# Random-feature attention: stacking the pieces directly from SBUF to SBUF instead of through DRAM

**Profiler page.** The page is one execution under the profiler, slowest core; times in us unless marked ns, Lnnn a source line. Parts: engine busy times, 40 slices in busy tenths (PEclk is TensorE's granted clock), DMA queues, the critical chain, the costliest instruction groups (busy, mean ns, idle before and its releaser), DMA issues. The chain is left out here.

```text
span 3003.6 us, 49919 instructions
## 1 busy us (share of the span) xinstructions
PE 2733.0 (91%) x16060; PEld 2367.6 (79%) x16062; DVE 1880.5 (63%) x4808; ACT 1060.1 (35%) x1987; POOL 456.9 (15%) x450
## 2 busy tenths in 40 slices
PE   7789999986684799999979999999999999999998
PEld 6678888886463689889857778888888888888887
DVE  5556665655113677777668875766666676666755
ACT  1167766761121343444333322322222222222322
POOL 1223222205344122222100010100001010010100
PEclk8889999995676899999989999999999999999999
DMA  3188888852554756656420000000000000000000
GB/s 117 39 237 246 250 241 240 249 176 65 149 175 126 158 133 152 154 139 155 92 71 1 1 28 0 28 0 14 14 0 28 0 28 0 0 28 0 7 20 27
DMA packets 169932, 269.25 MB, mean 90 GB/s; under 512 B 15394, under 2 KB 131205, under 8 KB 168401
## 3 DMA queue, kind: packets, MB, share of 16 engines
q1 hardware_dynamic: 162641, 259.23, 31.5%
q0 software_dynamic: 7168, 8.51, 0.9%
HBM read 139.36 MB, written 107.36 MB: 82 GB/s over the span
## 5 line engine op out<-in xcount | busy, mean ns | idle before, releaser
L2059 PE MATMUL gm_down<-gm_w,gm_hh 128*125 128x512 f32 x2048 | 722.6, 395 | 4.6 <-DVE gm_hl L69 4.6
L2060 PE MATMUL gm_down<-gm_w,gm_hl 128*125 128x256 f32 x2048 | 575.2, 281 | 0.0
L2059 PEld LDWEIGHTS gm_down<-gm_w,gm_hh 128*125 128x125 f32 x2048 | 379.4, 185 | 102.5 <-DVE gm_hl L69 8.4
L2007 ACT ACTIVATE gm_hid<-gm_up,gm_b 128x500 f32<-128x500 f32 x224 | 151.9, 678 | 692.3 <-PE gm_up L2067 687.2
L2060 PEld LDWEIGHTS gm_down<-gm_w,gm_hl 128*125 128x125 f32 x2048 | 380.7, 186 | 2.8
L69 DVE TENSOR_TENSOR gm_hl<-gm_hid,gm_hh 128x500 fp32r<-128x500 f32 x512 | 347.7, 679 | 32.0 <-ACT gm_hh L1983 14.6
L1906 DVE SCALAR_TENSOR_TENSOR H<-gm_down,gm_gate,H 125x256 f32 (+1 forms) x256 | 120.1, 481 | 328.0 <-PE gm_down L2060 328.0
L65 DVE CAST gm_hh<-gm_hid 128x500 fp32r<-128x500 f32 x480 | 224.5, 468 | 97.2 <-ACT gm_hid L2007 80.2
L1581 ACT ACTIVATE fe_phi<-fe_phi_ps 128x500 f32<-128x500 f32 x256 | 149.8, 586 | 283.8 <-PE fe_phi_ps L1635 283.6
L2067 PE MATMUL gm_up<-gm_xh,gm_w1h 128*128 (+1 forms) x576 | 227.7, 395 | 3.1 <-POOL gm_w1l L69 2.6
L2067 PE MATMUL gm_up<-gm_xl,gm_w1h 128*128 (+1 forms) x576 | 225.1, 391 | 0.0
(11 more groups left out here) (312 smaller groups left out, 5762.9 us busy)
## 6 DMA issues: line engine op xcount, KB each, us to landing
rel_t<-at_ts SPq DMA_DIRECT2D x16, 2048.0 KB, 12.1
fe_stk<-z_pieces SPq DMA_DIRECT2D x16, 2048.0 KB, 16.0
at_bias<-rel_t SPq DMA_DIRECT2D x16, 2000.0 KB, 9.1
rel_t<-at_ts SPq DMA_DIRECT2D x16, 1024.0 KB, 10.0
at_bias<-rel_t SPq DMA_DIRECT2D x16, 1024.0 KB, 6.4
gm_raw<-in_gm_w SPq DMA_DIRECT2D x16, 1024.0 KB, 5.3
rt_wt<-in_rt_w SPq DMA_DIRECT2D x64, 194.0 KB, 2.7
at_qs<-at_qp SPq DMA_DIRECT2D x96, 128.0 KB, 8.1
```

Source lines behind the costliest of these rows:

```text
L2007: nc.scalar.activation(hid[f % 2][:, :], up[f % 4][:, 0:CHUNK], ACT.Relu, bias=b1[:, ds(e, 1), f:f + 1].rearrange("p a f -> p (a f)")).the ...
L2059: nc.tensor.matmul(down[t][0:ROWS, :], hh[:, f, rows], w2[:, f, :, :].rearrange("p a d -> p (a d)"), start=(f == 0), stop=False)
L2060: last = nc.tensor.matmul(down[t][0:ROWS, 0:D], hl[:, f, rows], w2h[:, f, :], start=False, stop=(f == FT - 1))
```

**Timings so far.**

- median of 3 runs: 3005.32 us (2997.29 to 3009.86)
- profiled execution: its own time, its span: 3005.44 us, 3003.6 us
- TensorE matmul busy: 2733.0 us (91%)
- VectorE busy: 1880.5 us (63%)
- ScalarE busy: 1060.1 us (35%)
- GpSimd busy: 456.9 us (15%)
- hardware DMA queue: 259.23 MB, 31.5% of 16 engines
- first and last feature matmul (L1635) start: 992.9 us, 1499.7 us

**Reference program.**

```python
def _L1_attn_ref(x, W_attn, b_attn, W_proj, b_proj, omega):
    def _phi(x, omega):
        m = omega.shape[1]
        proj = jnp.einsum('bhtd,dm->bhtm', x, omega)
        norm_sq_half = 0.5 * jnp.sum(x * x, axis=-1, keepdims=True)
        return jnp.exp(proj - norm_sq_half) / math.sqrt(m)
    B, T, C = x.shape
    nh = N_HEAD
    d_h = C // nh
    qkv = x @ W_attn + b_attn
    q, k, v = jnp.split(qkv, 3, axis=-1)
    ...
    q = q * scale
    k = k * scale
    phi_q = _phi(q, omega)
    phi_k = _phi(k, omega)
    kv = phi_k[..., :, None] * v[..., None, :]
    S = jnp.cumsum(kv, axis=2)
    Z = jnp.cumsum(phi_k, axis=2)
    num = jnp.einsum('bhtm,bhtmd->bhtd', phi_q, S)
    den = jnp.einsum('bhtm,bhtm->bht', phi_q, Z)[..., None] + EPS
    y = num / den
    y = y.transpose(0, 2, 1, 3).reshape(B, T, C)
    return y @ W_proj + b_proj
...
h = h + _L1_attn_ref(_layernorm(h, axis=-1), ...)
h = h + _L1_ffn_ref(_layernorm(h, axis=-1), ...)
```

**Modification.** Each piece is written from SBUF straight into the stack by ten transfers (five slots, the high piece twice, two groups of heads each), all after the last low part is made and the stack is free. The rows of a stack lie dimension by dimension, so one slot fills every fifth row. For this the columns of the q and k weights and biases are reordered on the host from head by dimension to dimension by head, and the rows of omega likewise; `wst`, which took a high part on all rows and a low part on the first 16, now takes the low part on every fifth row through a pair of per-row factors (four small VectorE instructions in place of two, once). VectorE's wait before overwriting `lin`, and TensorE's before the first feature matmul of a sequence, are now both on the new semaphore.

```diff
@@ constants
-        omega, wst, causal = sb("omega", [P, M]), sb("wst", [P, M], R32), sb("causal", [P, S + ROWS])
+        omega, wst, causal = sb("omega", [P, M + 2]), sb("wst", [P, M], R32), sb("causal", [P, S + ROWS])
+        omega_high, omega_low, omega_side = sb("omega_high", [P, M], R32), sb("omega_low", [P, M]), sb("omega_side", [P, M])
@@ presplit, j == 5
-                split_high(nc.vector, wst[0:KS, :], omega[0:KS, :]).then_inc(consts, 1)
+                split_high(nc.vector, omega_high[0:KS, :], omega[0:KS, 0:M]).then_inc(consts, 1)
                 dve.wait_ge(consts, 1)
-                split_low(nc.vector, wst[0:HD, :], omega[0:HD, :], wst[0:HD, :]).then_inc(consts, 1)
+                split_low(nc.vector, omega_low[0:KS, :], omega[0:KS, 0:M], omega_high[0:KS, :]).then_inc(consts, 1)
+                nc.vector.tensor_scalar(omega_side[0:KS, :], omega_high[0:KS, :].bitcast(F32), omega[0:KS, M:M + 1], None, ALU.mult).then_inc(consts, 1)
+                dve.wait_ge(consts, 3)
+                nc.vector.scalar_tensor_tensor(wst[0:KS, :], omega_low[0:KS, :], omega[0:KS, M + 1:M + 2], omega_side[0:KS, :], ALU.mult, ALU.add).then_inc(consts, 1)
@@
-        zd = nc.dram_tensor("z_pieces", (2, 4, HD, HEADS, 2 * ZP), F32).ap()
@@
-        LIN, PIECES = 2 * G, 4
+        LIN, PIECES = 2 * G, SLOTS
@@ SyncE
-                def store(m):
+                def stack(m):

                     sp.wait_ge(z_low, (m + 1) * LIN)
                     if m == 0:
-                        sp.wait_ge(pads_cleared, PIECES * G)
-                    for i, piece in enumerate((zh.bitcast(F32), lin, sqh.bitcast(F32), sq)):
-                        for g in range(G):
-                            sp.dma_start(zd[m % 2, i, :, g * GH:(g + 1) * GH, :].rearrange("d h x -> h d x"),
-                                         piece[:, g, :, :].rearrange("p c t -> p (c t)")).then_inc(z_stored, 16)
-
-                def restack(m):
-
-                    sp.wait_ge(z_stored, (m + 1) * 16 * PIECES * G)
+                        sp.wait_ge(pads_cleared, (PIECES - 1) * G)
                     if m == 1:
                         sp.wait_ge(pool_added, B - FIRST)
                     since(sp, phi_mm, (m - 1) * HEADS)
-                    since(sp, stk_loaded, m * 16 * 2)
-                    rows = stk[m % 2].bitcast(F32)
-                    sp.dma_start(rows[0:HD, :, :, :].rearrange("d h c t -> d (h c t)"), zd[m % 2, 0, :, :, :].rearrange("d h x -> d (h x)")).then_inc(stk_loaded, 16)
-                    sp.dma_start(rows[HD:KS, :, :, :].rearrange("d h c t -> d (h c t)"), zd[m % 2, :, :, :, :].rearrange("i d h x -> (i d) (h x)")).then_inc(stk_loaded, 16)
+                    for i, piece in enumerate((zh.bitcast(F32), zh.bitcast(F32), lin, sqh.bitcast(F32), sq)):
+                        for g in range(G):
+                            sp.dma_start(stk[m % 2].bitcast(F32)[i:KS:SLOTS, g * GH:(g + 1) * GH, :, :].rearrange("d h c t -> d h (c t)"),
+                                         piece[:, g, :, :].rearrange("p c t -> p (c t)")).then_inc(stacked, 16)

                 for m in range(B):
-                    store(m)
-                    restack(m)
+                    stack(m)
@@ linear (VectorE)
-                    since(dve, z_stored, m * 16 * PIECES * G)
+                    since(dve, stacked, m * 16 * PIECES * G)
@@ features (TensorE)
-                        pe.wait_ge(stk_loaded, (n + 1) * 16 * 2)
+                        pe.wait_ge(stacked, (n + 1) * 16 * PIECES * G)
@@ start (TensorE)
-                    pe.wait_ge(consts, 2)
+                    pe.wait_ge(consts, 4)
@@ layout (host)
+    by_dim = lambda m: m.reshape(-1, G, GH, HD).transpose(0, 1, 3, 2).reshape(-1, D)
+    w, bias = (np.concatenate([by_dim(m[:, :D]), by_dim(m[:, D:2 * D]), m[:, 2 * D:]], 1) for m in (w, bias[None]))
...
-    io["fe_omega"] = np.concatenate([om, om, om, np.full((2 * HD, M), -0.5, np.float32)], 0)
+    half, is_low = np.full((HD, M), -0.5, np.float32), np.zeros((HD, 5, 2), np.float32)
+    is_low[:, 0, 1], is_low[:, 1:, 0] = 1.0, 1.0
+    io["fe_omega"] = np.concatenate([np.stack([om, om, om, half, half], 1), is_low], 2).reshape(5 * HD, M + 2)
```

More of the change, by code:

```diff
@@ L1313, in stage_features @@
         x_low, y_split, paused = sem("x_low"), sem("y_split"), sem("y_paused")
-        z_high, z_low, z_stored, stk_loaded = sem("z_high"), sem("z_low"), sem("z_stored"), sem("stk_loaded")
+        z_high, z_low, stacked = sem("z_high"), sem("z_low"), sem("stacked")
         pads_cleared = sem("pads_cleared")
@@ L2162, in layout @@
     w, bias = a["L1_attn_W_attn"], a["L1_attn_b_attn"]
+    by_dim = lambda m: m.reshape(-1, G, GH, HD).transpose(0, 1, 3, 2).reshape(-1, D)
+    w, bias = (np.concatenate([by_dim(m[:, :D]), by_dim(m[:, D:2 * D]), m[:, 2 * D:]], 1) for m in (w, bias[None]))
     io["fe_w"], io["fe_wo"] = w, a["L1_attn_W_proj"]
-    io["fe_bias"] = bias[:2 * D].reshape(2 * G, P).T
-    io["fe_bv"], io["fe_bo"] = bias[None, 2 * D:], a["L1_attn_b_proj"][None]
+    io["fe_bias"] = bias[0, :2 * D].reshape(2 * G, P).T
+    io["fe_bv"], io["fe_bo"] = bias[:, 2 * D:], a["L1_attn_b_proj"][None]
     om = a["L1_attn_omega"]
-    io["fe_omega"] = np.concatenate([om, om, om, np.full((2 * HD, M), -0.5, np.float32)], 0)
+    half, is_low = np.full((HD, M), -0.5, np.float32), np.zeros((HD, 5, 2), np.float32)
+    is_low[:, 0, 1], is_low[:, 1:, 0] = 1.0, 1.0
+    io["fe_omega"] = np.concatenate([np.stack([om, om, om, half, half], 1), is_low], 2).reshape(5 * HD, M + 2)
     s_, t_ = np.arange(ROWS)[:, None], np.arange(S)[None]
```

**Outcome.** New time over old: 0.9924, so faster.

| | before | after |
|---|---|---|
| median of 4 runs each | 3005.95 us (2997.29 to 3009.86) | 2982.52 us (2977.01 to 2985.30) |
| span of the profiled execution | 3003.6 us | 2978.1 us |
| last feature matmul starts | 1499.7 us | 1473.3 us |
| hardware DMA queue | 259.23 MB | 225.68 MB |

The ratio is 0.9924, with a 95% interval of 0.9896 to 0.9951: 23.4 us less. In the pair of profiles the whole difference has arisen by the end of the feature stage (1499.7 - 1473.3 = 26.4 us at the last feature matmul, 25.5 us at the end).

A forecast was written before the change was run, and what follows sets the result against it. The prediction took TensorE, nearly always busy in the feature stage and stopped only by the DMA wait for the stack, as the bound. Gains of 16.6 + 0.8 = 17.4 us took 3005.3 to 2988 us, range 2970 to 3018 us.

The forecast's parts named there:

- The main cause: Feature stage: serial stores and loads take 29.8 us, about the 32.7 us to the next first store; jitter reaches TensorE.
- the steady gain: Feature stage after the first sequence: TensorE's ten waits for the stack vanish, saving 16.6 us, taken as the ceiling there.
- The time of the new stack: Stack writes, each sequence: ten transfers at the old stores' rate take 17 us, landing the stack some 12 us earlier.
- The start: First stack wait of 25.3 us: at most 0.8 us gained, since ScalarE's table load fills the same time.
- The way to a slower kernel: VectorE's overwriting: 25 us stack writes stop it 3.3 us in about 14 sequences, about 3050 us; chance of slower 0.15.

**Why the prediction was right, and which of its terms was too small.**

**The main cause, as forecast.** Before, the time was lost in TensorE's wait for the stacked pieces: eight stores and then two loads, 29.8 us in series, while a sequence has 30.8 us of work and leaves 28.2 us between the first issue behind its last piece and the first matmul that needs the stack (1146.17 to 1174.35 us in the changed kernel). The change writes the stack in one step of 14.7 us, and the waits vanish. The prediction had this cause, but it set the 29.8 us beside the 32.7 us to the next sequence's first store, into which they would have fitted; that period of before already held a wait for a stack. That the length of the chain is the cause was shown from both sides. With the DRAM route kept and only cut into two halves, so that TensorE could start on the first, the kernel took 2979.0 us against 2982.5 us of the change. With the direct route and 5.8 MB of extra stores awaited for each sequence it took 3019.0 us, and with the same stores not awaited 2980.0 us. Neither the bytes nor the detour through DRAM as such cost anything that these times show.

**The term that was too small: the steady gain.** The prediction took the recorded waits for the stack, 16.6 us in ten sequences, for the ceiling of the gain in the steady part. Between the first exponentials and the last feature matmul the change gave 24.0 us (1499.7 - 993.72 = 506.0 us before, 1473.3 - 991.26 = 482.0 us after). Summed over stretches of 16 us, TensorE's idle time fell by 16.9 us (17.0 to 0.15 us), as forecast; but the granted clock also cost less, 1.9 instead of 6.9 us (each stretch's length times one minus its granted clock). Behind the wait of 2.27 us at the second sequence and that of 3.29 us at the last, matmuls ran at the lower level of 1.2 GHz, a pair of attention matmuls taking 1.04 instead of 0.59 us. A wait table has only the idle time; what the slower clock adds stands in busy time. These two make 21.9 of the 24.0 us; the last 2 us were not placed. The kernel with 5.8 MB of extra stores awaited for each sequence shows the same in large: 24.1 us idle and 15.2 us lost to the clock, 39.3 us in all, against 3.3 us where the same stores are not awaited.

The Trainium skill, in "TensorE: Matmul & The Clock Gate", section "HAM oscillation — how this bites in real kernels", describes a matmul loop whose DMA waits drop the clock, so that each next tile starts slow. The trace agrees for the waits of 2.27 and 3.29 us; behind the waits of 1.2 to 2.0 us in between the granted clock stayed at 1.00.

**The time of the new stack, nearly right.** The estimate of 17 us, at the rate of the old stores, came out at 14.7 us, so the stack lands 15 us earlier and not 12. Every length from there to about 26 us would have done: with fourteen extra stores of 256 KB behind each stack, all awaited by TensorE, the kernel still took 2981.6 us.

**The start, right.** The prediction gave the first wait of 25.3 us only 0.8 us, since ScalarE's table load ends 0.84 us before the first exponentials. The stack is there 18 us earlier, and the exponentials moved up to 0.02 us behind the table load, 0.8 us. They started 2.5 us earlier in all; the other 1.7 us are a spread that was there ahead of the change: the first issue of the stage came at 960.41 instead of 962.11 us, but also at 960.34 us in the kernel that keeps the DRAM route and only cuts it into halves, and as late as 964.79 us in one that has the change (with extra stores that nothing awaits).

**The way to a slower kernel, not taken.** The fear was that VectorE, which now waits for the whole stack before it overwrites the pieces, would stop if the writes to every fifth row took 25 us. They did not: the stack has landed some 5 us ahead of the first overwriting (first issue at 1022.95 us, 14.7 us to a full stack, overwriting at 1042.66 us), and 60 such instructions waited 0.5 us in all:

```profile
L1425 DVE TENSOR_SCALAR fe_lin<-fe_front,fe_bias 128x250 f32<-128x250 f32 x60 | 25.7, 471 | 0.5
```

**The sum.** 2988 us forecast, 2982.5 us measured, inside the range. The gain was 23.4 instead of 17.4 us. Its interval (14.7 to 31.3 us) includes 17.4, so the medians alone do not show a term too small; the pair of profiles does, with 5.0 us of clock behind the waits and 2 us not placed. The kernel with the DRAM route cut into halves, where the same waits are gone, gained 21.4 to 35.8 us by its interval.

**What to carry to other kernels.**

Compare the length of a serial transfer chain with the time that a period leaves for it: here anything up to about 26 us was free, and 29.8 us cost 23 us of the kernel. Take the time left from the first transfer to the first instruction that needs it, and from a stretch without waits: a period that already holds the wait is too long. If the chain is too long, letting the consumer start on the first half is worth as much as removing the detour, so try the cheap cut first. Price a TensorE wait by its idle time and by the granted clock of the stretch behind it, not by the wait table alone.

**What was not expected of the hardware.**

Rows of 2 KB from SBUF to a DRAM buffer and from SBUF to the stack went at very different rates with the DMA engines equally full. In the kernel with fourteen extra stores behind each stack those stores ran at 405 to 407 GB/s at a DMA share of 1.05 to 1.06 (1042 to 1050 us); the stack of the changed kernel, in eight of its microseconds (columns: stretch, us, busy us of PE, PEld, DVE, ACT and POOL with instructions, granted clock, DMA share, GB/s):

```profile
1026.00:1030.00 4.00, 4.00 (x25) 3.64 (x24) 3.94 (x9) 1.38 (x3) 0.00 (x0) 1.00 1.08 209
1030.00:1034.00 4.00, 4.00 (x28) 3.70 (x27) 2.19 (x5) 0.97 (x2) 1.11 (x2) 1.00 1.07 204
```

The Trainium skill, in "DMA: Bandwidth & Descriptors", section "Where 436 GB/s comes from", gives 435 GB/s as the ceiling of the SBUF ports and names it as the limit between SBUF and SBUF. The stores to DRAM come near that figure; the SBUF-to-SBUF transfers of this kernel reach half of it. Whether that is because each byte passes the SBUF side twice, or because a transfer's rows go to only 16 partitions, no run here tells.

The clock did not follow the length of the wait alone. In the changed kernel with twenty-two extra stores awaited for each sequence the matmuls behind a wait of 2.92 us were at full speed, while those behind a wait of 2.27 us in the kernel before took 1.04 us a pair:

```profile
1227.03 0.49 PE L1643 MATMUL fe_phi_ps<-fe_stk,fe_wst 80*128 80x500 f32 x1 [2.92 <-DMA extra_rows<-fe_wl]
1227.36 0.59 PE L1649 MATMUL fe_att_ps<-fe_phi 128*125 128x250 f32 x2
```

```profile
1024.69 0.79 PE L1635 MATMUL fe_phi_ps<-fe_stk,fe_wst 80*128 80x500 f32 x1 [2.27 <-DMA fe_stk<-z_pieces]
1025.27 1.04 PE L1641 MATMUL fe_att_ps<-fe_phi 128*125 128x250 f32 x2
```
